# Squares on ScalarE, a later turn of the keys, unread products at stage starts, and a new order of folding

## What was changed

Six edits. In the shared-key stage ScalarE squares each group of queries straight from the product buffer, behind its copy, and GpSimd's program is gone; the next products into that buffer wait for the squares. There the turn of the keys on TensorE moves behind the weighing, and VectorE normalises the keys before it scales the scores. At the start of the shared-key, block feed-forward, self-attention and routing stages TensorE does 3, 8, 5 and 4 products of 512 columns that nobody reads, and 32 more behind the routing's last product. In the folding, four of the eight pairs of output-weight products stand in front and the other four between the first products.

```diff
@@ -346,6 +346,12 @@
                 if cross and isinstance(i, int) and i < 1:
                     keep_busy(2)
 
+            def keep_busy(products):
+                for n in range(products):
+                    nc.tensor.matmul(ps_o[:, :], ident, consts[:, 0:512], start=True, stop=True)
+
+            if not cross:
+                keep_busy(5)
             run_steps(pe, step, -2, TILES, 2, TILES - 3)
 
         if background:
@@ -564,7 +570,7 @@
             def queries(t, u, g):
                 if g == 0:
                     pe.wait_ge(s["xnT_ready"], t + 1)
-                wait_count(pe, s["q_ready"], 4 * t + g - 1)
+                wait_count(pe, s["squares_ready"], 4 * t + g - 1)
                 for h in range(PER):
                     head = PER * g + h
                     for c in range(KC):
@@ -624,6 +630,11 @@
                                             start=(h == 0), stop=(h == HEADS - 1))
                 last.then_inc(s["out_made"], 1)
 
+            def keep_busy(products):
+                for n in range(products):
+                    nc.tensor.matmul(ps_out[:, :], ident, consts[:, 0:512], start=True, stop=True)
+
+            keep_busy(3)
             pe.wait_ge(s["ones_ready"], 1)
 
             def step(i, u, live):
@@ -636,7 +647,6 @@
                     turn(i + 2)
                 if live(1):
                     queries(i + 1, 1 - u, 2)
-                    turn_keys(i + 1)
                 if live(2):
                     pe.wait_ge(s["xnT_ready"], i + 3)
                 if live(0):
@@ -644,6 +654,7 @@
                 if live(-1):
                     weigh(i - 1, 1 - u)
                 if live(1):
+                    turn_keys(i + 1)
                     queries(i + 1, 1 - u, 3)
                 if live(2):
                     keys(i + 2, u)
@@ -663,6 +674,9 @@
                 act.wait_ge(s["q_made"], 4 * t + g + 1)
                 nc.scalar.copy(qT[:, :, g, :].rearrange("p b (h q) -> p h b q", h=PER),
                                ps_q[g % 2][:, :].rearrange("p (h b q) -> p h b q", h=PER, b=TB)).then_inc(s["q_ready"], 1)
+                nc.scalar.activation(qT_squared[:, :, g, :].rearrange("p b (h q) -> p h b q", h=PER),
+                                     ps_q[g % 2][:, :].rearrange("p (h b q) -> p h b q", h=PER, b=TB), ACT.Square)\
+                  .then_inc(s["squares_ready"], 1)
 
             def turned_out(t, u):
                 act.wait_ge(s["turned"], t + 1)
@@ -712,16 +726,6 @@
                     squares_out(i + 2)
 
             run_steps(act, step, -2, TILES, 2, TILES - 3)
-
-        @block.gpsimd
-        def _(pool):
-            def step(i, u, live):
-                for g in range(GROUPS):
-                    pool.wait_ge(s["q_ready"], 4 * i + g + 1)
-                    nc.gpsimd.tensor_tensor(qT_squared[:, :, g, :], qT[:, :, g, :], qT[:, :, g, :], ALU.mult)\
-                      .then_inc(s["squares_ready"], 1)
-
-            run_steps(pool, step, 0, TILES - 1, 0, TILES - 1, 1)
 
         @block.vector
         def _(dve):
@@ -808,10 +812,10 @@
                     scores_turned(i)
                 if live(-2) or live(0) or live(1):
                     all_roots(i, live)
+                if live(1):
+                    normalise_keys(i + 1)
                 if live(0):
                     scale(i)
-                if live(1):
-                    normalise_keys(i + 1)
                 if live(-2):
                     residual(i - 2)
                 if live(0):
@@ -915,6 +919,11 @@
                 if live(1):
                     route(i + 1)
 
+            def keep_busy(products):
+                for n in range(products):
+                    nc.tensor.matmul(ps_out[:, :], ident, consts[:, 0:512], start=True, stop=True)
+
+            keep_busy(8)
             run_steps(pe, step, -1, TILES, 2, TILES - 2)
 
         @block.scalar
@@ -1088,19 +1097,18 @@
                                                 r2[g][:, n * DC:(n + 1) * DC], start=True, stop=True)
                 last.then_inc(s["a_made"], 1)
 
+            for pair in range(2):
+                for n in range(2):
+                    out_weights(pair, n)
             for g in range(2):
-                out_weights(g, 0)
+                out_weights(2 + g, 0)
                 first_products(g, range(0, half // 2))
-                out_weights(g, 1)
+                out_weights(2 + g, 1)
                 first_products(g, range(half // 2, half)).then_inc(s["r1_made"], 1)
-            second_products(0)
-            for n in range(2):
-                out_weights(2, n)
-            second_products(1)
-            third_products(0)
-            for n in range(2):
-                out_weights(3, n)
-            third_products(1)
+            for g in range(2):
+                second_products(g)
+            for g in range(2):
+                third_products(g)
             pe.wait_ge(s["last_ready"], 2)
             nc.tensor.transpose(ps_last[:, 0:BATCH], last_twice[:, :, :].rearrange("b n d -> b (n d)"),
                                 ident[0:BATCH, 0:BATCH]).then_inc(s["last_turned"], 1)
@@ -1606,6 +1614,7 @@
     slot_sum = sb("slot_sum", [P, SLOTS])
     ps_T = [pb("ps_T0"), pb("ps_T1")]
     ps_logits, ps_before, ps_counts = pb("ps_logits"), pb("ps_before"), pb("ps_counts")
+    ps_unread = pb("ps_unread")
     names = ("xn_ready turned xnT_ready logits_made exps_ready chosen counted placed ones_ready tokens_ready prob_ready "
              "dve_roots dve_route scattered x_stored").split()
     s = {n: sem(n) for n in names}
@@ -1636,6 +1645,11 @@
                                             start=(c == 0), stop=(c == KC - 1))
                 last.then_inc(s["logits_made"], 1)
 
+            def keep_busy(products):
+                for n in range(products):
+                    nc.tensor.matmul(ps_unread[:, :], ident, consts[:, 0:512], start=True, stop=True)
+
+            keep_busy(4)
             for t in range(TILES + 1):
                 if t < TILES:
                     turn(t)
@@ -1647,6 +1661,7 @@
             chosen = own[:, :, :].rearrange("p t e -> p (t e)")
             nc.tensor.matmul(ps_counts[:, 0:flat], ones[:, :], chosen, start=True, stop=True).then_inc(s["counted"], 1)
             nc.tensor.matmul(ps_before[:, 0:flat], consts[:, C_BEFORE:C_BEFORE + P], chosen, start=True, stop=True).then_inc(s["counted"], 1)
+            keep_busy(32)
 
         @block.scalar
         def _(act):
```

## The computation

```python
x = x + xattn0(layernorm(x), ctx_512)          # small cross attention
x = x + attn0(layernorm(x))                    # shared-key attention, 16 heads of 128
x = x + ffn0(layernorm(x))                     # 4 of 16 blocks per token
x = x + xattn1(layernorm(x), ctx_512)          # latent attention; its weights are folded first
x = x + attn1(layernorm(x))                    # small self attention
x = x + ffn1(layernorm(x))                     # each token to 1 of 8 experts

def attn0(x):                                  # the shared-key attention
    xn = layernorm(x) * g_norm
    q, (k, v) = heads(xn @ Wq), split(xn @ Wkv)
    q = 4 * l2norm(16 * q);  k = 4 * l2norm(k)   # l2norm: t * rsqrt(sum(t * t) + 1e-12)
    o = softmax(q @ k.T) @ v
    return layernorm(merge(o) @ Wout) * g_out

def ffn1(x):
    route = sigmoid(x @ router_w)
    e = argmax(route)
    return route[e] * ((silu(x @ gate_w[e]) * (x @ up_w[e])) @ down_w[e])
```

## Where the time went without the edit

| | us |
|---|---|
| median of 3 runs | 1362.37 (1360.64 to 1362.51) |
| profiled execution, its own time | 1361.74 |
| its span | 1359.6 |
| TensorE products busy | 1194.1 (88%) |
| TensorE weight loads busy | 937.0 (69%) |
| VectorE busy | 791.5 (58%) |
| ScalarE busy | 494.9 (36%) |
| GpSimd busy | 294.1 (22%) |
| mean granted TensorE clock | 0.936 |

### One profiled run, no edit

How to read it: one execution, slowest core, us unless ns; L and a number is a source line. 1 busy time by engine, 2 the same in 40 slices (tenths; PEclk the granted TensorE clock), 3 DMA queues, 4 the chain that set the end, 5 groups by cost and what they waited for, 6 DMA issues and landing times. The chain is left out here.

```text
span 1359.6 us, 32882 instructions
## 1 busy us (share of the span) xinstructions
PE 1194.1 (88%) x12727; PEld 937.0 (69%) x12728; DVE 791.5 (58%) x1938; ACT 494.9 (36%) x1442; POOL 294.1 (22%) x361
## 2 busy tenths in 40 slices
PE   3999799999999958999979999999949997629997
PEld 1777577777777648888776777777638886516665
DVE  3788655465565445555228888888837997402221
ACT  0666332232232212211026556555515764102221
POOL 0400031121122100000233555555310000042222
PEclk9999899999999988999769999999979998559999
DMA  8200000000000009100101111111146000122221
GB/s 254 91 0 0 1 1 1 0 0 0 0 0 0 0 7 297 22 0 0 32 9 27 49 48 47 47 47 46 36 172 217 0 0 4 59 79 39 40 40 16
DMA packets 54223, 58.78 MB, mean 43 GB/s; under 512 B 12176, under 2 KB 46096, under 8 KB 53520
## 3 DMA queue, kind: packets, MB, share of 16 engines
q1 hardware_dynamic: 50080, 53.67, 14.0%
q0 software_dynamic: 4080, 4.22, 1.6%
HBM read 48.38 MB, written 10.41 MB: 43 GB/s over the span
## 5 line engine op out<-in xcount | busy, mean ns | idle before, releaser
L1444 ACT ACTIVATE xattn_exps<-xattn_ps_s,xattn_top 128x256 f32<-128x256 f32 x256 | 118.0, 475 | 77.8 <-DVE xattn_top L1509 77.8
L721 POOL TENSOR_TENSOR attn_qT_squared<-attn_qT 128x512 f32<-128x512 f32 x64 | 67.1, 1048 | 344.0 <-ACT attn_qT L664 344.0
L571 PEld LDWEIGHTS attn_ps_q<-attn_xnT,w_b_q 128*128 128x128 f32 x1024 | 120.6, 195 | 23.9 <-issue 14.1
L571 PE MATMUL attn_ps_q<-attn_xnT,w_b_q 128*128 128x128 f32 x1024 | 127.6, 281 | 0.0
L623 PE MATMUL attn_ps_out<-w_b_o,attn_oT 128*128 128x256 f32 x512 | 116.3, 386 | 8.7 <-ACT attn_oT L683 5.2
L623 PEld LDWEIGHTS attn_ps_out<-w_b_o,attn_oT 128*128 128x128 f32 x512 | 98.2, 194 | 23.6 <-issue 6.0
L664 ACT COPY attn_qT<-attn_ps_q 128x512 f32<-128x512 f32 x64 | 37.3, 582 | 165.3 <-PE attn_ps_q L571 165.3
L1516 DVE STREAM_TRANSPOSE xattn_expsT<-xattn_exps 128x1024 f32<-128x1024 f32 x64 | 79.4, 1241 | 21.7 <-ACT xattn_exps L1444 21.7
L1506 DVE TENSOR_REDUCE xattn_raw_top<-xattn_ps_s 128x4 f32<-128x1024 f32 x64 | 77.8, 1216 | 14.0 <-PE xattn_ps_s L1356 13.9
L1381 PE MATMUL xattn_ps_o<-all_d_b,xattn_ctxT 128*128 128x256 f32 x256 | 63.9, 406 | 16.4 <-POOL xattn_ctxT L1285 16.2
L1356 PE MATMUL xattn_ps_s<-xattn_kT,xattn_qT 64*32 64x256 f32 x2048 | 69.5, 381 | 2.9 <-ACT xattn_exps L1444 2.9
(11 more groups left out here) (284 smaller groups left out, 2457.1 us busy)
## 6 DMA issues: line engine op xcount, KB each, us to landing
xattn_inverse<-xattn_inverse_rows SPq DMA_DIRECT2D x32, 256.0 KB, 4.1
all_c<-in_ctx SPq DMA_DIRECT2D x64, 64.0 KB, 1.9
moe_gate<-in_f_gate SPq DMA_DIRECT2D x8, 512.0 KB, 7.6
moe_up<-in_f_up SPq DMA_DIRECT2D x8, 512.0 KB, 7.4
moe_down<-in_f_down SPq DMA_DIRECT2D x8, 512.0 KB, 9.8
sorted_x<-all_zeros SPq DMA_DIRECT2D x1, 2944.0 KB, 13.8
experts_x_in<-sorted_x SPq DMA_DIRECT2D x23, 128.0 KB, 2.4
all_x<-in_x SPq DMA_DIRECT2D x4, 512.0 KB, 9.9
```

Source lines behind the costliest of these rows:

```text
L571: last = nc.tensor.matmul(ps_q[g % 2][:, h * P:(h + 1) * P], wq[:, c, head * DH:(head + 1) * DH], xnT[u][:, c, :], start=(c == 0), stop=(c ...
L721: nc.gpsimd.tensor_tensor(qT_squared[:, :, g, :], qT[:, :, g, :], qT[:, :, g, :], ALU.mult)\
L1444: nc.scalar.activation(exps[g % 2][:, nkeys * k:nkeys * (k + 1)], ps_s[g % 2][:, nkeys * k:nkeys * (k + 1)], ACT.Exp, bias=top[u][:, n:n + ...
```

## Timing with the edit

Faster: a run takes 2.8% less time than it did.

The changed kernel takes 1325.13 us (median of 4 runs, 1323.35 to 1326.58) against 1362.44 us: a ratio of 0.9723, 95% interval 0.9701 to 0.9745, or 37.3 us less. The profiled execution took 1324.78 us with a span of 1322.5 us; the mean granted clock rose from 0.936 to 0.963.

A forecast was written before the change was run, and what follows sets the result against it. The prediction took TensorE as the bound where the change acts. Shared-key stage -17 us, three stage starts and the experts -10, folding -5 and routing -3 summed to -35 us, giving 1327 us, range 1312 to 1344 us.

The forecast's parts named there:

- its two terms: Shared-key stage: -17 us from the wait for the normalised keys and -2.5 us from unread products at its start.
- the feed-forward: Start of the block feed-forward stage: unread products fit into the pause and hold the clock, -2.5 us.
- the folding: Folding: wide products in front only delay the fall of the clock, -5 us.
- the experts: Start of the experts: the 32 unread products hold the clock, -2.5 us.
- The step that failed: Shared-key stage: later turn and earlier key normalisation remove most of TensorE's 19.9 us wait; -17 us.
- ScalarE's squares: Shared-key stage: 64 passes of about 0.58 us, counted as hidden in ScalarE's 165.3 us of waiting before its copies.
- The 3 us of the wait: Shared-key stage: the part of the 19.9 us wait for the normalised keys expected to come back.
- The stage starts: Three stage starts and the experts: unread products fit into the pause and hold the clock, -2.5 us each, together -10.
- The routing: Routing: four products lift the clock, its narrow products let it fall again, -3 us.

## Afterwards

### Why the total was right, and which steps were not

The prediction was 1327 us, 35 us less, with 1312 to 1344 us as its range; 1325.13 us was measured, 37.3 us less. The total met by luck, because errors cancelled: the shared-key stage gave 7.7 us more than its two terms, and the feed-forward, the folding and the experts 8.0 us less than theirs.

**The main cause is the squares' move off GpSimd, and the prediction had counted it as nothing.** It said that the turn of the keys on TensorE, moved behind the weighing, and the keys, normalised earlier, would save most of the 19.9 us for which TensorE waited, and that squares on ScalarE were merely hidden. With the squares' move as the only edit the shared-key stage fell from 348.98 to 326.39 us, 22.6 of the 27.2 us that the whole change took from it, and the kernel from 1364.49 to 1345.85 us; the wait fell from 19.9 to 0.1 us. The wait was made by GpSimd: beside its squares of 1.04 us, small root operations of VectorE took 0.90 to 1.03 us instead of 0.18, thirty of them over the 16 tiles and 22.8 us more in all, and the keys are the end of that chain. With GpSimd squaring as well, into a tile that nobody reads, the kernel took 1366.56 us and the wait was 19.8 us again. The mean of one of these root operations was 340 ns before, 178 ns without GpSimd's squares, 340 ns with the unread ones.

The Trainium skill, page "SBUF — State Buffer", section "Who interferes with whom", states that a VectorE instruction with two SBUF inputs contends with a GpSimd instruction that reads SBUF, and calls the ports that they share an exclusive lock. The trace agrees: each of the thirty slow root operations began inside a square and ended 0.02 to 0.04 us behind it, and 28 of them read two inputs from SBUF (the other two read one). VectorE's row sums of the exponentials, with one input, began inside a square 13 times and took 0.67 us there as elsewhere.

**The step that failed: the new order was to take the wait away, and by itself it moves about half of it.** With the later turn and the earlier keys as the only edits the kernel took 1354.29 us, and the stage was 11.2 us shorter, where 17 were said. The prediction had TensorE standing still in only one place of the stage; in the kernel before it also stood 8.7 us ahead of the output products, 5.2 of them for ScalarE's copies of the outputs. With the new order TensorE no longer waited for the keys, but the same late roots feed the exponentials, and the copies of the outputs stand behind those on ScalarE: TensorE now waited 14.4 us for them. Next to the moved squares little is left for the order: the stage fell by 22.6 us with the squares alone, and three unread products at its start explain 2.5 us more (the first scores came 16.96 us behind the stage's first root operation, then 14.50). That would make 323.9 us; the three profiled kernels with all edits of this stage took 321.8 to 323.8 us, so 0 to 2 us are left, no more than the same code differs by itself.

**ScalarE's squares were hidden, as said.** The prediction put them behind ScalarE's waiting for the products. They took 39.5 us in all, and no wait of TensorE's products for them shows. The 3 us of the wait that it let come back did not: 0.0 us was left. What was missing was the price of leaving the squares on GpSimd.

**The stage starts held at two places of four.** The prediction had the unread products fit into the pause before a stage's first work and hold the clock, 2.5 us each. The shared-key start gave 2.5 us and the self attention 2.9. The block feed-forward lost 1.8 us: its eight products could begin only when TensorE entered the stage, 5.29 us after its last product. That was at the stage's first root operation, and in the kernel before the first turn came 4.53 us behind that. Eight products of 0.9 us are 7.2 us even at full clock, so they could not fit. The granted clock had also just fallen, to 0.50 for the first three microseconds, so they took 8.61 us, and the first turn came 8.44 us behind that root operation. Without them the stage took 148.28 us instead of 149.79. The experts gave 0.8 us: the 32 products ended at 1175.37 us, the experts began at 1178.52, and the granted clock fell within their first products, to 0.50 from 1180 to 1182 us (0.85 in the ten microseconds from 1180).

**The folding gave 3.0 us where 5 were said, and the mechanism named is not shown.** The prediction let the wide products in front delay the fall of the clock. It fell about 8 us into the folding before and 10 after. But with the old order put back into the changed kernel it fell at about 10 us too, and the folding took 41.44 us against 40.74. In the six profiled kernels with the old order the fall came anywhere from 2 to 10 us in, and the folding took 41.4 to 49.1 us; in the two with the new order it came at 10 and 12 us, and the folding took 40.7 and 39.1 us. That would fit a delay, but two are too few to show one; what sets that moment is open. That the clock does not rise again held: the long runs of narrow products stayed at 0.50 with TensorE busy throughout.

**The routing gave 2.7 us, 3 were said,** in the way that was said: four products raised the clock, and it fell again among the narrow ones, 0.97 in the four microseconds from 1128 and 0.50 in the next four.

### What to carry to other kernels

Before an operation on GpSimd is called free because its engine is idle and nobody waits for it, look whether VectorE's instructions that run beside it are longer than their like elsewhere; a mean of 340 ns, where most of the instructions take 180, is a sign. Here a chain of tiny dependent operations paid for it: thirty of 0.18 us were each held until a 1.04 us square ended.

When a wait is long, look what made the awaited thing late before moving the one who waits: a later consumer uncovers the next that hangs on the same chain. Unread products that hold the clock must fit into the pause ahead of the stage's first work: in the self attention five of them took 4.53 us of a 4.54 us pause and the stage gained 2.9 us, in the feed-forward eight took 8.61 us of a 4.53 us pause and the stage lost 1.8 us. They are judged by the stage's own length, not by the clock.

### What was not expected of the hardware

- A 1.04 us square on GpSimd stretches an 18-column operation of VectorE from 0.18 to 1.02 us.
- The same code took different times: the folding in its old order 41.4 to 49.1 us over the six profiled kernels that have it, and the latent attention 314.15 to 321.00 us over all eight. In the latent attention TensorE waited 15.6 to 20.9 us for rows that GpSimd multiplies behind a transfer; that this alone makes the spread wasn't tried. Differences of some 5 us of the whole kernel therefore say little of a small edit here, and such edits were read from their stage.
